# Graph attention on one core: two row tiles per head weighed in two-part fp16, three leaky sums per head by a rectifying pass and an accumulating DMA

## The edit

- Tiles 1 and 6 of each head (SPLIT) are weighed in two fp16 parts. ScalarE writes the high part of PT from PSUM, VectorE the low part; Wh of the head gets a high part (ScalarE) and a low part (VectorE). TensorE then issues two fp16 matmuls per piece, one 130 columns wide (high PT by both parts of Wh), one 65 wide (low PT by the high part).
- In tiles 5, 8 and 10 (SOFT) the leaky sum is not formed by VectorE: ScalarE writes relu(0.8 (d + e_src)) five tiles ahead (AHEAD), and a DMA issued by GpSimd adds 0.2 d to it. The buffers E for this are two.
- The finished tiles are read, normalised and stored by VectorE straight from PSUM; ScalarE's copies and GpSimd's arithmetic of the stage are gone. b4 is added to x by VectorE in the stage before (it was ScalarE's copy there), and Wh is kept at a fixed scale, taken back when normalising.
- The last tile's transposes, and two products of the last layer, run over the full 128 rows and columns.

```diff
+SPLIT = (1, 6)
+SOFT = (5, 8, 10)
+AHEAD = 5
...
             for h in range(H):
-                if h:
-                    pool.wait_ge(rec_ready, 2 * h)
-                    normalise(h - 1, 1, TA, T - TA).then_inc(norm_done, 1)
-                for t in range(h, T, H):
-                    pool.wait_ge(o_done, h * T + TA)
-                    nc.gpsimd.tensor_tensor(r_x[:, t, :], r_x[:, t, :], brow[:], ALU.add).then_inc(b4_added, 1)
-                pool.wait_ge(rec_ready, 2 * h + 1)
-                normalise(h, 0, 0, TA).then_inc(norm_done, 1)
+                for k in range(len(SOFT)):
+                    b = (h + k) % 2
+                    pool.wait_ge(leak_ready, h + 1)
+                    pool.wait_ge(relu_part, len(SOFT) * h + k + 1)
+                    nc.gpsimd.dma_start(E[:, b, :], drow[:, h % 2, 1, :], accum_op=ALU.add).then_inc(soft_landed[b], 16)
...
             def take_pt(n, s):
...
+                if s % T in SPLIT:
+                    nc.scalar.activation(PT16[:, s % 2, 0, :], src, ACT.Copy, scale=P_SCALE).then_inc(pt_ready, 1)
+                else:
+                    nc.scalar.activation(PT[:, s % 2, :], src, ACT.Copy).then_inc(pt_ready, 1)
...
+            def leaky(hp, s):
+
+                first = isinstance(hp, int) and hp == 0
+                hh, t = divmod(s, T)
+                k = SOFT.index(t)
+                u = hh * T + SOFT[0] if k == 2 else (hh - 1) * T + SOFT[k + 1]
+                if u >= 0 or not first:
+                    act.wait_ge(g_ready, hp * 2 * T + u + 1)
+                act.wait_ge(ld_d[hh], 16 * (hp + 1))
+                nc.scalar.activation(E[:, (hh + k) % 2, :], drow[:, hh, 0, :], ACT.Relu, scale=1.0 - LEAK,
+                                     bias=es_pair[:, s:s + 1]).then_inc(relu_part, 1)
...
                     if not (first and s == 0):
-                        take_pt(n - 1, (s - 1) % 2)
-                    if t == 3 and not (first and hh == 0):
...
-                        raw(2 * hp + hh - 1, 1, 7, TA, T - TA).then_inc(enc_b, 1)
-                    if t == 5 and hh == 0:
-                        leak(2 * hp + 1, 1, hp + 1)
-                    if t == 5 and hh == 1 and not ends:
-                        leak(2 * hp + 2, 0, hp + 2)
-                    if t == 8:
...
-                        raw(2 * hp + hh, 0, 6, 0, TA).then_inc(enc_a, 1)
+                        take_pt(n - 1, (s - 1) % (2 * T))
+                    if t == 0:
+                        h = 2 * hp + hh
+                        if not (first and hh == 0):
+                            act.wait_ge(o_done, (h - 1) * T + SPLIT[-1] + 1)
+                        nc.scalar.activation(wh_parts[:, :, 1, 0:HD], Wh[:, :, bass.ts(h, 1), 0:HD].rearrange(
+                            "p t h d -> p t (h d)"), ACT.Copy).then_inc(wp_hi, 1)
+                    if t + AHEAD in SOFT:
+                        leaky(hp, s + AHEAD)
+                    if t == T - 2 and hh == 0:
+                        leak(1, hp + 1)
+                    if t == T - 2 and hh == 1 and not ends:
+                        leak(0, hp + 2)
...
             def take_enc(ch, h, bank, t0, nt):
...
+                ch(v.tensor_scalar(rsum[:, 0:nt], rsum[:, 0:nt], wh_back[:], None, ALU.mult))
+                ch(v.tensor_tensor(enc[:, t0:t0 + nt, bass.ts(h, HD)], src[:, :, 0:HD],
+                                   rsum[:, 0:nt].unsqueeze(2).broadcast_to([P, nt, HD]), ALU.mult))
+                e = enc[:, SPLIT[bank - 6], bass.ts(h, HD)]
+                return v.scalar_tensor_tensor(out=e, in0=ps[:, bank, 0:HD], scalar=rsum[:, f:f + 1], in1=e,
+                                              op0=ALU.mult, op1=ALU.add)
+
+            def turn_lo(hp, s):
+
+                hh, t = divmod(s, T)
+                dve.wait_ge(pt_ready, hp * 2 * T + s + 1)
+                b = 3 * (s % 2)
+                v.scalar_tensor_tensor(out=PT16[:, s % 2, 1, :], in0=ps[:, b:b + 3, :].rearrange("p b i -> p (b i)")[:, 0:NP],
+                                       scalar=P_SCALE, in1=PT16[:, s % 2, 0, :], op0=ALU.mult,
+                                       op1=ALU.subtract).then_inc(pt_lo, 1)
 
             def scores(hp):
...
-                    ch(v.scalar_tensor_tensor(out=G[:, b, :], in0=drow[:, hh, 0, :], scalar=es_pair[:, s:s + 1],
-                                              in1=drow[:, hh, 1, :], op0=ALU.add, op1=ALU.max))
+                    if t in SOFT:
+                        k = SOFT.index(t)
+                        e = (hh + k) % 2
+                        src = E[:, e, :]
+                        dve.wait_ge(g_ready, n)
+                        dve.wait_ge(soft_landed[e], 16 * (3 * hp + (hh * len(SOFT) + k) // 2 + 1))
+                    else:
+                        src = G[:, b, :]
+                        ch(v.scalar_tensor_tensor(out=G[:, b, :], in0=drow[:, hh, 0, :], scalar=es_pair[:, s:s + 1],
+                                                  in1=drow[:, hh, 1, :], op0=ALU.add, op1=ALU.max))
...
+                    if t == 2:
+                        dve.wait_ge(wp_hi, h + 1)
+                        v.tensor_tensor(wh_parts[:, :, 0, 0:HD], Wh[:, :, bass.ts(h, 1), 0:HD].rearrange(
+                            "p t h d -> p t (h d)"), wh_parts[:, :, 1, 0:HD], ALU.subtract).then_inc(wp_ready, 1)
+                    if t - 2 in SPLIT:
+                        turn_lo(hp, s - 2)
                     if t == 10:
-                        dve.wait_ge(enc_a, 2 * hp + hh + 1)
-                        v.reciprocal(rs_raw[:, 0, 0:TA], rs_raw[:, 0, 0:TA]).then_inc(rec_ready, 1)
+                        dve.wait_ge(o_done, h * T + TA)
+                        take_enc(ch, h, 6, 0, TA).then_inc(enc_a, 1)
+                        dve.wait_ge(enc_a, h + 1)
                     if t == 5 and not (first and hh == 0):
-                        dve.wait_ge(enc_b, 2 * hp + hh)
-                        v.reciprocal(rs_raw[:, 1, 0:T - TA], rs_raw[:, 1, 0:T - TA]).then_inc(rec_ready, 1)
+                        dve.wait_ge(o_done, h * T)
+                        take_enc(ch, h - 1, 7, TA, T - TA).then_inc(enc_b, 1)
+                        dve.wait_ge(enc_b, h)
...
             def weigh(n, s, h, hh, t):
...
+                if t in SPLIT:
+                    k = splits(t)
+                    if k == 0:
+                        pe.wait_ge(wp_ready, h + 1)
+                    pe.wait_ge(pt_lo, len(SPLIT) * h + k + 1)
+                    both = ps[:, bank, 0:2 * c0].rearrange("p (c d) -> p c d", c=2)[:, :, 0:HW]
+                    for j in range(T):
+                        hi, lo = (PT16[:, s % 2, c, bass.ts(j, P)] for c in range(2))
+                        if j:
+                            mm(ps[:, bank, c0:c0 + HW], lo, wh_parts[:, j, 1, :], start=False, stop=False)
+                        last = mm(both, hi, wh_parts[:, j], start=(j == 0), stop=(j == T - 1))
+                        if j == 0:
+                            mm(ps[:, bank, c0:c0 + HW], lo, wh_parts[:, j, 1, :], start=False, stop=False)
```

More of the change, by code:

```diff
@@ L33 @@
 TA = 6
+SPLIT = (1, 6)
+SOFT = (5, 8, 10)
+AHEAD = 5
+WH_SCALE = 2.0 ** -20
 H = 8
@@ L110, in build @@
         rsum = sb("rsum", [P, 8])
-        rs_raw = sb("rs_raw", [P, 2, TA])
+        wh_back = sb("wh_back", [P, 1])
         brow = sb("brow", [P, D])
@@ L175, in build @@
         o += NP
+        wh_parts = s32[:, o:o + T * HW].bitcast(F16).rearrange("p (t c d) -> p t c d", t=T, c=2)
+        o += T * HW
+        assert o <= T * NP
+        E = at32[:, 6 * N + NP:8 * N + NP].rearrange("p (b i) -> p b i", b=2)
+        assert 8 * N + NP <= 9 * NP
         enc = r_y[:].rearrange("p c t d -> p (c t d)").bitcast(F32).rearrange("p (t d) -> p t d", t=T)
         PT = r_st
+        PT16 = r_st[:].rearrange("p b i -> p (b i)").bitcast(F16).rearrange("p (b c i) -> p b c i", b=2, c=2)
         encT = at32[:, 0:KD * NP].rearrange("p (k i) -> p k i", k=KD)
@@ L251, in build @@
         ld_d = [sem(f"ld_d{b}") for b in range(2)]
+        leak_ready, relu_part, soft_landed = sem("leak_ready"), sem("relu_part"), [sem(f"soft_landed{b}") for b in range(2)]
+        wp_hi, wp_ready, pt_lo = sem("wp_hi"), sem("wp_ready"), sem("pt_lo")
         pad_ready, g_ready, p_ready, pt_ps, pt_ready = (
@@ L254, in build @@
         o_done, enc_a, enc_b, d_used = sem("o_done"), sem("enc_a"), sem("enc_b"), sem("d_used")
-        leak_ready = sem("leak_ready")
-        rec_ready, norm_done = sem("rec_ready"), sem("norm_done")
-        dve_w, dve_p, dve_g, dve_m, dve_3 = sem("dve_w"), sem("dve_p"), sem("dve_g"), sem("dve_m"), sem("dve_3")
+        dve_g, dve_m, dve_3 = sem("dve_g"), sem("dve_m"), sem("dve_3")
         elu_e, elu_done, encT_ps, encT_ready = sem("elu_e"), sem("elu_done"), sem("encT_ps"), sem("encT_ready")
@@ L276, in build, with rows, splits @@
         CHN = [(0, 512), (512, 512), (1024, N - 1024)]
-        def rows(j):
-            return LAST if isinstance(j, int) and j == T - 1 else P
+        def rows(t):
```

(119 more changed lines are left out.)

6 lines of the change are left out of this document (removed).

## The program it belongs to

```python
Wh = jnp.einsum('nf,hfd->hnd', x, W)
e_src = jnp.einsum('hnd,hd->hn', Wh, a1)
e_dst = jnp.einsum('hnd,hd->hn', Wh, a2)
e = jax.nn.leaky_relu(e_src[:, :, None] + e_dst[:, None, :], 0.2)
e = jnp.where(adj[None] > 0, e, -9e15)
att = jax.nn.softmax(e, axis=-1)
h = jnp.einsum('hnm,hmd->hnd', att, Wh)
h = jax.nn.elu(h)
```

## The kernel as it stood

| what | value |
|---|---|
| time, median of 3 | 973.75 us (971.7 to 975.13) |
| the profiled execution: time, span | 970.59 us, 968.8 us |
| busy over the span: PE, DVE, ACT, POOL | 94%, 73%, 45%, 7% |
| attention stage, first exponentials to the last weighing | about 348 to 658 us of the span |
| leaky sums (L1104), mean over all 88 | 1726 ns |
| minimum with mask (L1107), mean over all 88 | 1643 ns |
| accumulating DMAs of an earlier stage (r_st<-r_s, r_xs<-r_s; 704 KB), issue to landing | 7.2 us, 10.7 us |
| granted TensorE clock, 360 to 650 us | 1.00 of full speed |

### Its profile

The page is one execution under the profiler, slowest core; times in us unless marked ns, Lnnn a source line. Parts: engine busy times, 40 slices in busy tenths (PEclk is TensorE's granted clock), DMA queues, the critical chain, the costliest instruction groups (busy, mean ns, idle before and its releaser), DMA issues.

```text
span 968.8 us, 15965 instructions
## 1 busy us (share of the span) xinstructions
PE 915.3 (94%) x6107; PEld 622.3 (64%) x6107; DVE 710.5 (73%) x1335; ACT 432.8 (45%) x459; POOL 65.8 (7%) x54
## 2 busy tenths in 40 slices
PE   1999999999999979999999999998998999999994
PEld 0444454444445479999999999995444665565541
DVE  5598964306544499999999999978597566776774
ACT  3691451002211168887878778776422212112110
POOL 0020000000000002113012011100000100000000
PEclk9999989999999989999999999999999999999997
DMA  9678120005111230000000000001000011121110
GB/s 368 241 171 303 61 106 3 0 1 186 59 66 49 69 122 30 1 31 30 1 30 13 16 29 0 0 0 58 0 1 1 30 37 44 40 79 39 40 51 17
DMA packets 17932, 58.73 MB, mean 61 GB/s; under 512 B 2187, under 2 KB 3083, under 8 KB 17886
## 3 DMA queue, kind: packets, MB, share of 16 engines
q1 hardware_dynamic: 17310, 55.22, 15.7%
q0 software_dynamic: 576, 2.88, 1.6%
HBM read 51.35 MB, written 3.87 MB: 57 GB/s over the span
## 4 chain that ended last, share of the span: by engine, by line
PE 74%; DVE 13%; ACT 2%; issue 2%; DMA 1%; DVEq 0%; ACTq 0%
PE ps L1467 21%; PE ps L1393 20%; PE ps L1341 16%; PE ps L1481 11%; PE ps L1511 2%; DVE r_s L917 2%; PE ps L1613 1%; DVE bns L898 1%; PE ps L1534 1%; DVE bns L933 1%; DVE r_x L930 1%; DVE r_st L909 1%; DVE r_y L1193 1%; DVE r_x L903 1%; DMA r_st<-in_adj_dram 1%
## 5 line engine op out<-in xcount | busy, mean ns | idle before, releaser
L1467 PE MATMUL ps<-r_s,r_st 128*128 (+6 forms) x1936 | 218.2, 269 | 0.0
L1467 PEld LDWEIGHTS ps<-r_s,r_st 128*128 128x128 f32 (+3 forms) x1936 | 215.4, 188 | 0.0
L1104 DVE SCALAR_TENSOR_TENSOR r_at<-r_at,es_pair 128x1354 f32<-128x1354 f32 x88 | 151.9, 1726 | 6.6 <-ACT r_s L651 3.0
L1107 DVE CUSTOM_DVE_ANT_0 r_at<-r_at,r_s 128x1354 f32<-128x1354 f32 x88 | 144.6, 1643 | 3.8
L628 ACT ACTIVATE r_st<-ps 128x1408 f32<-128x1408 f32 x88 | 118.2, 1344 | 57.4 <-PE ps L1481 57.4
L1393 PE MATMUL ps<-r_y,r_s 128*128 (+3 forms) x924 | 107.1, 277 | 0.8 <-DVE r_s L1215 0.8
L1393 PEld LDWEIGHTS ps<-r_y,r_s 128*128 128x128 f16 x924 | 69.0, 98 | 38.0 <-DVE r_s L1215 1.0
L1393 PE MATMUL ps<-r_at 128*128 128x512 f16 (+1 forms) x363 | 81.9, 385 | 3.1 <-DVE r_at L1245 3.1
L1341 PE MATMUL ps<-r_y,r_at 128*128 128x512 f16 x363 | 80.0, 379 | 0.0
L1341 PE MATMUL ps<-r_xs,r_s 128*128 128x512 f16 x363 | 79.8, 383 | 0.0
L766 ACT ACTIVATE r_s<-r_s,nmax,k 128x1354 f32<-128x1354 f32 x11 | 16.7, 1516 | 119.3 <-DVE nmax L1240 119.3
(11 more groups left out here) (247 smaller groups left out, 1071.4 us busy)
## 6 DMA issues: line engine op xcount, KB each, us to landing
r_st<-in_adj_dram SPq DMA_DIRECT2D x22, 677.0 KB, 3.9
r_s<-in_adjT_dram SPq DMA_DIRECT2D x3, 2112.0 KB, 19.7
r_at<-e_dst_rows SPq DMA_DIRECT2D x8, 677.0 KB, 4.0
r_st<-in_adj_dram SPq DMA_DIRECT2D x6, 704.0 KB, 6.1
r_xs<-in_adj_dram SPq DMA_DIRECT2D x5, 704.0 KB, 6.2
r_y<-in_xT_dram SPq DMA_DIRECT2D x4, 704.0 KB, 8.3
r_x<-in_x_dram SPq DMA_DIRECT2D x1, 2816.0 KB, 16.4
out_dram<-r_x SPq DMA_DIRECT2D x10, 256.0 KB
```

The costliest lines, as they stand in the source:

```text
L1104: ch(v.scalar_tensor_tensor(out=G[:, b, :], in0=drow[:, hh, 0, :], scalar=es_pair[:, s:s + 1], in1=drow[:, hh, 1, :], op0=ALU.add, op1=ALU ...
L1107: v.tensor_tensor_reduce(out=G[:, b, :], in0=G[:, b, :], in1=mask[:, t, :], scale=-1.0, scalar=BIG, op0=ALU.add, op1=ALU.min, accum_out=nm ...
L1467: last = mm(ps[0:w, bank, c0:c0 + HW], PT[0:r, s % 2, j * P:j * P + w], Wh[0:r, j, bass.ts(h, 1), :].rearrange("p h d -> p (h d)"), start= ...
```

## Measured

Run time stayed within half a per cent, up by 0.44%.

| | before | after |
|---|---|---|
| time, median of 12 runs each | 973.12 us | 977.21 us |
| ratio after / before | | 1.0044 (95% interval 1.0026 to 1.0063) |
| span of the profiled execution | 968.8 us | 975.2 us |
| attention stage: first mask pass to first transpose behind it | 315.9 us | 318.2 us |
| one head (mean of four) | 38.6 us | 39.3 us |

A forecast was written before the change was run, and what follows sets the result against it. VectorE, longest at 36.7 us per head, plus 0.6 of waiting gives 37.3, 1.4 less than before and 11 us over eight heads; about 1.5 us is added before the stage. Forecast 964 us, between 953 and 977.

The forecast's parts named there:

- TensorE's gain: Attention stage, split tiles: weighing about 1.1 us, 1.45 less than fp32; 2.9 us less per head, about 0.3 taken back.
- The busy times: Attention stage, per head after the change: TensorE alone 36.1 us, VectorE 36.7, ScalarE near 35.
- The relief from GpSimd's arithmetic: VectorE's leaky sums, 1.73 us beside GpSimd's arithmetic and not 1.62: its removal gives back about 1 us per head.
- three engines stand within 2 us of each other: Attention stage: TensorE, VectorE and ScalarE need nearly equal time per head, behind two-deep buffers.
- so I add 0.6 to the longest: Attention stage: 0.6 us of waiting added to VectorE's 36.7 us, making 37.3 us per head.
- strongest way to slower: VectorE waits at each low half for ScalarE's high half, 1.6 us twice per head: 39.9 us, kernel 984; slower: 0.17.
- a late VectorE finds the high half done: Low halves in the attention stage: the wait of some 1.6 us, twice per head, was thought to shrink.
- The accumulating transfers: DMAs of the leaky sums: landed in 7.2 to 10.7 us before, have about 12 here, which should do.
- New fills and the bias sums: Before the attention stage: new fills and the bias sum add about 1.5 us to the kernel.

## Afterwards

### Why the prediction was wrong

It forecast 964 us, 953 to 977, faster than before; 977.2 was measured, and the kernel before at 973.1. The main cause: with the change VectorE, not TensorE, sets the length of a head, and the forecast counted its work but only 0.6 of the 3.0 us in which it stands between its instructions. A head takes 39.3 us, VectorE is busy for 36.3 of them, and its largest single wait, 1.0 us per head, is for ScalarE's fp16 high half. With a VectorE pass of the same length that doesn't wait there (and so doesn't write the true low half), a head took 38.2 us and the kernel was 0.27% faster than before the change instead of 0.44% slower.

- TensorE's gain was sized right. A split weighing was forecast at 1.1 us, 1.45 less than in fp32. In the trace it takes 1.0 us from its first matmul (515.66) to the next transpose (516.65), and an fp32 weighing in a full row 2.4 (643.08 to 645.48), so 1.4 less. But with 5 of 11 products left out of every fp32 weighing, and TensorE busy for 61 us instead of 74 in 78, pairs of heads still took 78.65 us: TensorE's work was no longer what a head waits for.
- The busy times came out close: VectorE 36.7 us forecast (its terms as written add to 36.8), 36.3 measured; ScalarE near 35, 34.6 measured. The relief from GpSimd's arithmetic was put too low: about 1 us was given back, for the leaky sums alone. Their mean fell from 1726 ns to 1625, but the mask pass's fell too, from 1643 to 1566 and its longest from 2528 to 1571, which is 0.8 us more over the eleven of a head. In the kernel before, the leaky sums and mask passes with a GpSimd instruction beside them took 2067 and 1928 ns in the mean, the others 1626 and 1565. The Trainium skill, "GPSIMD Engine Reference", section "1. Specifications", says that GpSimd shares SBUF interfaces with VectorE and contends with its instructions that have two SBUF inputs, as both of these passes have; the traces agree.
- The step that failed is the sentence that three engines stand within 2 us of each other, "so I add 0.6 to the longest". Between VectorE's busy time and the head lay 3.0 us: 1.0 before the low half, 2.0 in many short waits. The head came to 39.3 us where 37.3 was forecast, 2.4 more of standing less 0.4 of work. That such short waits stay even when VectorE is far behind the others is shown with all leaky sums back on VectorE: no wait at any low half, TensorE idle for 4.3 us per head, and VectorE still stood for 1.8.
- The forecast named the wait as its strongest way to slower (1.6 us at both low halves, 984 us) and then argued it away: "a late VectorE finds the high half done". That holds at tile 1, whose low half follows two full tiles. It fails at tile 6, since its low half comes right behind tile 8, whose leaky sum the change itself moved away: VectorE passes that tile in 1.6 us, and ScalarE needs 2.65 for an exponential and the high half. So one half of the change made the other half's wait; with the leaky sums back on VectorE it was 0.0 us. It costs 1.0 us once per head, against none in the forecast and 1.6 us twice in its slower case, and the time of 977.2 us lies between the 964 and 984 of the two. Splitting tile 7 instead of tile 6 didn't avoid it: 0.7 to 0.8 us stayed, and a head was 0.5 us shorter.
- The other 2.0 us of VectorE's standing (for its own small results in the read-outs and at the short tiles, the pair's copy of e_src, the next head's row times 0.2, and some 0.04 us before nearly every mask pass) are read from the trace; no run took them away, and how much of them a better order would give back stays open.
- The accumulating transfers, for which the forecast had about 12 us of time, landed 5.3 us after issue, and nothing waited for them. With plain copies in their place and no rectifying passes at all, pairs of heads took the same 78.65 us.
- New fills and the bias sums ahead of the stage were forecast at 1.5 us. From the first pass of the projection to the first mask pass the trace is 0.75 us longer than before.
- The two halves by themselves: fp16 alone, with all leaky sums on VectorE, 2.7% slower than before; the sums moved alone, 0.9992, no difference. Before the change a head took 38.6 us, all of it TensorE busy, with 36.9 of work on VectorE. The fp16 half alone lifts VectorE's work to 40.8 us, over the old head; the other half alone leaves TensorE at 38.9. Together they bring both engines' work under 38 us, and VectorE's waits then put the head above the old one.

### What to carry to other kernels

Where two engines are both above nine tenths, relief for one is worth only the distance to the other's busy time plus its waits; list the waits that the second engine already has, and write down in which order it meets the new ones. Before putting a pass that waits for another engine into an in-order list, compare what stands in front of it with what the other engine must do meanwhile: here 1.6 us of mask pass against 2.65 us of exponential and copy, and a wait of 1.0 us. And when one change shortens some steps of a regular pattern, look whether another part of the change relies on those steps being long.

### What the runs showed that was not expected

Taking work from TensorE lowered its granted clock. With 6 of 11 products in each fp32 weighing it was busy for 59.91 and 60.91 us in two stretches of 78 us and was granted 0.96 and 0.93 of full speed there (2.4 GHz being full, 1.2 GHz the lower of the two levels between which this is a mean), where the changed kernel, at 73.78 us busy, had 1.00. With all leaky sums on VectorE, where TensorE was busy for 70.19 and 69.06 us in the same stretches, it was 0.98 in both. With 6 of 11 products:

```profile
422.00:500.00 78.00, 59.91 (x544) 56.53 (x543) 72.02 (x106) 68.61 (x54) 5.17 (x6) 0.96 0.33 72
```

The part behind the attention stage, which does the same work in both, took 317.2 us instead of 311.3, with a clock of 0.95 instead of 1.00 from 658 to 760 us. So the kernel's ratio of 1.0019 says less about the stage than the stage itself, which was 1.9 us shorter. Each of these clocks is of one traced execution. An experiment that leaves work out of TensorE is best read from the stretch in question and not from the kernel's time.

A pass that reads PSUM and a pass that reads SBUF of the same shape took the same time on VectorE (1622 and 1621 ns for 128 x 1408, the first from PSUM and SBUF, the second from SBUF alone).
